# Second attention: output sums by fp32 matmuls with a 0/1 matrix, no group-loop operation with two SBUF operands

## The edit

The output sums are made on TensorE: a matrix gather (128 x 9, ones where the row modulo 32 is the column) is built once, and for each of the eight 128x128 blocks of a group one fp32 matmul with the block as the stationary operand and gather as the moving one takes the place of the transpose, and of VectorE's sum. The sums stay in PSUM, 16 columns apart; one reciprocal and one multiplication per group read them there, for both halves, where there were two of each and two reductions. There is one O job in a group, at 12, in place of two, at 12 and 17.25. The partial maxima are laid out as pairs in mx (filled once with MASKED), and one reduction with one SBUF operand into a new tile, top, joins them, in place of a tensor_tensor with two. ScalarE's two copies of the result signal once, after the second.

```diff
--- before.py
+++ after.py
@@ -1855,17 +1855,18 @@
         sb = lambda n, shape, dt=F32: c.sb(f"a1_{n}", shape, dt, ctx)
         sem = lambda n: c.sem(f"a1_{n}")
         prob = [sb(f"prob{kt}", [P, 2, S if kt < TB // 2 else BANK]) for kt in range(TB)]
-        mx, mrow = sb("mx", [P, 2, 2, TB]), sb("mrow", [TB, 2, P], F16)
+        mx, top, mrow = sb("mx", [P, 2, TB, 2]), sb("top", [P, 2, TB]), sb("mrow", [TB, 2, P], F16)
 
         o_sb = sb("o_sb", [P, 2, 2, J, P])
-        o_sum, o_inv = sb("o_sum", [P, 2, 2, J, ONE + 1]), sb("o_inv", [P, 2, 2, J])
+        gather, o_inv = sb("gather", [P, ONE + 1]), sb("o_inv", [P, 2, 2, J])
+        OUT_COLS = 16
 
         SC = [[(0, 0, P), (2, 0, 3 * P)], [(3, 0, BANK)], [(1, 0, 2 * P), (5, BANK, 6 * P)], [(4, 0, BANK)], [(5, 0, BANK)],
               [(4, BANK, 5 * P), (6, BANK, 7 * P)], [(6, 0, BANK)], [(7, 0, BANK)], [(7, BANK, S)]]
         NS, HALF = len(SC), TB // 2
 
 
-        PLACES = {"X": range(TB), "S": [-10, -10, -9.75, -9.25, -7.75, -7, -6.25, -6, -4.25], "M": [-3], "C": [6.25, 9.75], "O": [12, 17.25]}
+        PLACES = {"X": range(TB), "S": [-10, -10, -9.75, -9.25, -7.75, -7, -6.25, -6, -4.25], "M": [-3], "C": [6.25, 9.75], "O": [12]}
         PLAN = sorted(((kind, g, i) for g in range(G1) for kind in PLACES for i in range(len(PLACES[kind]))),
                       key=lambda job: TB * job[1] + PLACES[job[0]][job[2]])
         WORK = [job for job in PLAN if job[0] in "SMO"]
@@ -1874,8 +1875,9 @@
         s_made, scan_done, max_ready, m_made, mrow_ready = (sem(n) for n in ("s_made", "scan_done", "max_ready", "m_made", "mrow_ready"))
         max_set = [sem(f"max_set{i}") for i in range(2)]
         prob_zeroed, early_chosen = sem("prob_zeroed"), sem("early_chosen")
-        q_chosen, x_made, exp_done, ctx_made, o_ready, o_made, sum_ready, inv_ready, att_ready = (
-            sem(n) for n in ("q_chosen", "x_made", "exp_done", "ctx_made", "o_ready", "o_made", "sum_ready", "inv_ready", "att_ready"))
+        q_chosen, x_made, exp_done, ctx_made, o_ready, o_made, inv_ready, att_ready = (
+            sem(n) for n in ("q_chosen", "x_made", "exp_done", "ctx_made", "o_ready", "o_made", "inv_ready", "att_ready"))
+        mx_filled, gather_ready = sem("mx_filled"), sem("gather_ready")
 
 
         EARLY = 6
@@ -1887,6 +1889,10 @@
 
         def x_bank(n, half):
             return c.psum[:, 2 + 2 * (n % 2) + half, :]
+
+        def sums(g):
+
+            return work(("O", g, 0))[:, 0:2 * J * OUT_COLS].rearrange("p (h j m) -> p h j m", h=2, j=J)
 
         with nc.Block() as block:
             @block.sync
@@ -1903,7 +1909,7 @@
                     n = WORK.index(job)
                     if n >= EARLY + 2:
                         before = WORK[n - 2]
-                        pe.wait_ge({"S": scan_done, "M": mrow_ready, "O": sum_ready}[before[0]], COUNT[before])
+                        pe.wait_ge({"S": scan_done, "M": mrow_ready, "O": att_ready}[before[0]], COUNT[before])
 
                 def scan(g, i):
 
@@ -1925,7 +1931,7 @@
 
                     work_free(("M", g, 0))
                     pe.wait_ge(max_ready, g + 1)
-                    pe.transpose(work(("M", g, 0))[0:TB, 0:P], mx[:, g % 2, 0, :], c.ident[:, :]).then_inc(m_made, 1)
+                    pe.transpose(work(("M", g, 0))[0:TB, 0:P], top[:, g % 2, :], c.ident[:, :]).then_inc(m_made, 1)
 
                 def scores(g, kt):
 
@@ -1947,7 +1953,7 @@
 
                     pe.wait_ge(exp_done, TB * g + HALF * (part_ + 1))
                     if part_ == 0:
-                        wait(pe, o_ready, 2 * g)
+                        wait(pe, o_ready, g)
                     if g == 0:
                         pe.wait_ge(prob_zeroed, HALF - 1)
                     for half in ((1, 0) if part_ == 0 else (1,)):
@@ -1959,12 +1965,15 @@
                                              prob[kt][:, g % 2, b + a:b + BANK], start=(part_ == 0), stop=(part_ == 1 or half == 0))
                     last.then_inc(ctx_made, 1)
 
-                def outputs(g, half):
-
-                    work_free(("O", g, half))
-                    pe.wait_ge(o_ready, 2 * g + half + 1)
-                    for j in range(J):
-                        last = pe.transpose(work(("O", g, half))[:, j * P:(j + 1) * P], o_sb[:, g % 2, half, j, :], c.ident[:, :])
+                def outputs(g, _i):
+
+                    work_free(("O", g, 0))
+                    if g == 0:
+                        pe.wait_ge(gather_ready, 1)
+                    pe.wait_ge(o_ready, g + 1)
+                    for half in range(2):
+                        for j in range(J):
+                            last = pe.matmul(sums(g)[:, half, j, 0:ONE + 1], o_sb[:, g % 2, half, j, :], gather[:, :], start=True, stop=True)
                     last.then_inc(o_made, 1)
 
                 for kind, g, i in PLAN:
@@ -1985,10 +1994,11 @@
                 def output(g):
 
                     act.wait_ge(ctx_made, 2 * g + 2)
-                    wait(act, o_made, 2 * g - 2)
+                    wait(act, o_made, g - 1)
                     for half in range(2):
-                        act.activation(o_sb[:, g % 2, half, :, :].rearrange("p j (t r) -> p t j r", t=HALF),
-                                       c.psum[:, 6 + half, :].rearrange("p (t j r) -> p t j r", t=HALF, j=J), ACT.Copy).then_inc(o_ready, 1)
+                        last = act.activation(o_sb[:, g % 2, half, :, :].rearrange("p j (t r) -> p t j r", t=HALF),
+                                              c.psum[:, 6 + half, :].rearrange("p (t j r) -> p t j r", t=HALF, j=J), ACT.Copy)
+                    last.then_inc(o_ready, 1)
 
                 for g in range(G1):
                     for kt in range(TB):
@@ -1999,6 +2009,8 @@
 
             @block.gpsimd
             def _(pool):
+                pool.memset(mx[:, :, :, :], MASKED).then_inc(mx_filled, 1)
+                pool.wait_ge(mx_filled, 1)
                 for kt in range(1, HALF):
                     pool.memset(prob[kt][:, :, 0:kt * P], 0.0).then_inc(prob_zeroed, 1)
                 pool.wait_ge(prob_zeroed, HALF - 1)
@@ -2011,16 +2023,17 @@
                 def scan(g, i):
 
                     dve.wait_ge(s_made, NS * g + i + 1)
-                    if i == 0:
-                        wait(dve, m_made, g - 1)
+                    if g == 0 and i == 0:
+                        dve.wait_ge(mx_filled, 1)
                     col = 0
                     for t, a, e in SC[i]:
-                        last = dve.tensor_reduce(mx[:, g % 2, a // BANK, t:t + 1], work(("S", g, i))[:, col:col + e - a], AX.X, ALU.max)
+                        last = dve.tensor_reduce(mx[:, g % 2, t, a // BANK:a // BANK + 1], work(("S", g, i))[:, col:col + e - a], AX.X, ALU.max)
                         col += e - a
                     last.then_inc(scan_done, 1)
                     if i == NS - 1:
                         dve.wait_ge(scan_done, NS * (g + 1))
-                        dve.tensor_tensor(mx[:, g % 2, 0, HALF:TB], mx[:, g % 2, 0, HALF:TB], mx[:, g % 2, 1, HALF:TB], ALU.max).then_inc(max_ready, 1)
+                        wait(dve, m_made, g - 1)
+                        dve.tensor_reduce(top[:, g % 2, :], mx[:, g % 2, :, :], AX.X, ALU.max).then_inc(max_ready, 1)
 
                 def maxima(g, _i):
 
@@ -2028,25 +2041,20 @@
                     wait(dve, max_set[g % 2], 16 * (g // 2))
                     dve.tensor_copy(mrow[:, g % 2, :], work(("M", g, 0))[0:TB, 0:P]).then_inc(mrow_ready, 1)
 
-                def outputs(g, half):
-
-                    n = 2 * g + half
-                    dve.wait_ge(o_made, n + 1)
-                    dve.tensor_reduce(o_sum[:, g % 2, half, :, :],
-                                      work(("O", g, half)).rearrange("p (j q m) -> p j m q", j=J, m=R)[:, :, 0:ONE + 1, :],
-                                      AX.X, ALU.add).then_inc(sum_ready, 1)
-                    dve.wait_ge(sum_ready, n + 1)
-                    dve.reciprocal(o_inv[:, g % 2, half, :], o_sum[:, g % 2, half, :, ONE]).then_inc(inv_ready, 1)
-                    dve.wait_ge(inv_ready, n + 1)
-                    dve.tensor_tensor(att[:, half, g * J * HD1:(g + 1) * J * HD1].rearrange("p (j d) -> p j d", j=J),
-                                      o_sum[:, g % 2, half, :, 0:HD1], o_inv[:, g % 2, half, :].unsqueeze(2).broadcast_to([P, J, HD1]),
-                                      ALU.mult).then_inc(att_ready, 1)
-
+                def outputs(g, _i):
+
+                    dve.wait_ge(o_made, g + 1)
+                    dve.reciprocal(o_inv[:, g % 2, :, :], sums(g)[:, :, :, ONE]).then_inc(inv_ready, 1)
+                    dve.wait_ge(inv_ready, g + 1)
+                    dve.tensor_tensor(att[:, :, g * J * HD1:(g + 1) * J * HD1].rearrange("p h (j d) -> p h j d", j=J), sums(g)[:, :, :, 0:HD1],
+                                      o_inv[:, g % 2, :, :].unsqueeze(3).broadcast_to([P, 2, J, HD1]), ALU.mult).then_inc(att_ready, 1)
+
```

(3 more changed lines are left out.)

## The program it belongs to

```python
def _L1_attn_ref(x, wq, wk, wv, wo):
    # DIM 256, 32 query heads, 8 key/value heads, head size 8; 2 x 1024 tokens
    ...
    q = (x @ wq).reshape(b, s, N_HEADS, HEAD_DIM).transpose(0, 2, 1, 3)
    k = (x @ wk).reshape(b, s, N_KV_HEADS, HEAD_DIM).transpose(0, 2, 1, 3)
    v = (x @ wv).reshape(b, s, N_KV_HEADS, HEAD_DIM).transpose(0, 2, 1, 3)
    ...
    scores = jnp.einsum('bhqd,bhkd->bhqk', q, k) / HEAD_DIM ** 0.5
    causal = jnp.tril(jnp.ones((s, s), dtype=bool))
    scores = jnp.where(causal[None, None], scores, -jnp.inf)
    probs = jax.nn.softmax(scores, axis=-1)
    out = jnp.einsum('bhqk,bhkd->bhqd', probs, v)
    out = out.transpose(0, 2, 1, 3).reshape(b, s, DIM)
    return out @ wo
x = x + _layernorm(_L0_attn_ref(_layernorm(x), ...))
x = x + _layernorm(_L0_ffn_ref(_layernorm(x), ...))
x = x + _layernorm(_L1_attn_ref(_layernorm(x), L1_attn_wq, L1_attn_wk, L1_attn_wv, L1_attn_wo))
x = x + _layernorm(_L1_ffn_ref(_layernorm(x), ...))
```

## Where the time went without the edit

| | us |
|---|---|
| time, median of 3 (lowest, highest) | 706.32 (705.61, 707.3) |
| span of the profiled execution, core 5, the slowest | 705.3 |
| span of the loop on core 5, first scan matmul to last division | about 560.5 to 668.8 |

### Profiler output for the unedited kernel

One profiled execution on the slowest core, in us unless ns is written; L12 is line 12 of the kernel. 1 busy time (PEld: TensorE's weight loads), 2 busy tenths in 40 slices (PEclk: granted clock), 3 DMA queues, 4 the chain that ended last, 5 costly groups with the idle time before them and its releaser, 6 DMA issues. The chain is left out here.

```text
span 705.3 us, 15452 instructions; the slowest of 8 cores (692.4 to 705.3 us)
## 1 busy us (share of the span) xinstructions
PE 631.5 (90%) x5928; PEld 458.2 (65%) x5928; DVE 553.3 (78%) x1125; ACT 414.4 (59%) x882; POOL 322.5 (46%) x263
## 2 busy tenths in 40 slices
PE   6689999999999999999999999887896578499796
PEld 5447877877877877778777677665464433244395
DVE  6777888888888888988988888677868878777246
ACT  5476676676666767666666666554644425065532
POOL 1363645645645735645546456104904499400010
PEclk9899999999999999999999999999999769699989
DMA  8931131221221221221311212003100130000000
GB/s 249 249 84 37 48 77 36 57 68 34 66 69 31 69 68 30 70 54 32 83 36 49 47 31 46 1 1 84 34 1 8 55 133 2 0 1 2 1 1 16
DMA packets 25675, 36.32 MB, mean 51 GB/s; under 512 B 8129, under 2 KB 13826, under 8 KB 25602
## 3 DMA queue, kind: packets, MB, share of 16 engines
q1 hardware_dynamic: 25602, 35.33, 20.0%
HBM read 18.00 MB, written 0.26 MB: 26 GB/s over the span
## 5 line engine op out<-in xcount | busy, mean ns | idle before, releaser
L529 POOL TENSOR_TENSOR a_swp<-a_swp,a_sin 128x512 f32<-128x512 f32 x60 | 77.2, 1287 | 60.6 <-DMA a_swp<-a_lin 60.6
L980 DVE TENSOR_REDUCE a_nmax<-psum 128x1 f32<-128x1024 f32 (+7 forms) x128 | 95.6, 747 | 3.2 <-PE psum L646 3.2
L831 ACT ACTIVATE a_prob_big<-psum,a_nmax 128x1024 f32<-128x1024 f32 (+1 forms) x64 | 61.1, 954 | 59.9 <-DVE a_nmax L980 58.2
L533 POOL TENSOR_TENSOR a_rope<-a_swp,a_cosd 128x512 f32<-128x512 f32 x60 | 79.9, 1332 | 4.7
L974 DVE TENSOR_TENSOR a_pt_lo_big<-psum,a_pt_hi_big 128x512 f16<-128x512 f32 (+3 forms) x128 | 69.3, 582 | 11.9 <-ACT a_pt_hi_big L825 11.9
L673 PE MATMUL psum<-a_pt_hi_big,a_v_hi 128*128 128x128 f16 x416 | 73.0, 219 | 1.4 <-issue 1.0
L673 PE MATMUL psum<-a_pt_lo_big,a_v_hi 128*128 128x128 f16 x416 | 73.0, 219 | 0.0
L673 PE MATMUL psum<-a_pt_hi_big,a_v_lo 128*128 128x128 f16 x416 | 73.0, 219 | 0.0
L1983 ACT ACTIVATE a_prob<-psum 128x1024 f32<-128x1024 f32 (+3 forms) x64 | 39.3, 652 | 51.3 <-PE psum L1942 35.8
L645 PE MATMUL psum<-a_k_hi,a_q_hi 128*128 128x384 f16 (+1 forms) x192 | 63.3, 329 | 6.3 <-POOL a_q_lo L540 6.3
L540 POOL TENSOR_TENSOR a_q_lo<-a_rope,a_q_hi 128x512 f16<-128x512 f32 x30 | 34.8, 1161 | 71.3 <-ACT a_q_hi L800 71.3
(11 more groups left out here) (288 smaller groups left out, 1950.5 us busy)
## 6 DMA issues: line engine op xcount, KB each, us to landing
a_swp<-a_lin SPq DMA_DIRECT2D x124, 128.0 KB, 2.4
a_w_raw<-in_L_attn_Wqkv_dram SPq DMA_DIRECT2D x16, 384.0 KB, 3.5
a_wo_raw<-in_L_attn_Wo_dram SPq DMA_DIRECT2D x1, 2048.0 KB
f_raw<-in_L_ffn_w_dram SPq DMA_DIRECT2D x2, 704.0 KB, 6.3
x<-in_x_dram SPq DMA_DIRECT2D x2, 512.0 KB, 5.6
a_rope_tab<-in_rope_dram SPq DMA_DIRECT2D x2, 512.0 KB, 6.5
f_raw<-in_L_ffn_w_gate_dram SPq DMA_DIRECT2D x1, 1024.0 KB, 5.2
f_raw<-in_L_ffn_w_up_dram SPq DMA_DIRECT2D x1, 1024.0 KB, 7.7
```

Of the source, the lines that this page charges most:

```text
L529: eng.tensor_tensor(swapped_rows, swapped_rows, sin[:, ch * BANK:(ch + 1) * BANK], ALU.mult).then_inc(sin_done, 1)
L533: eng.tensor_tensor(turned_rows, swapped_rows, times_cos, ALU.add).then_inc(rope_ready, 1)
L831: act.activation(prob[p % 2][:, (p // 2) % 2, 0:BLOCKS[p] * P], scores_row(p), ACT.Exp, bias=nmax[:, b, p:p + 1], accum_out=rowsum[:, b, p ...
L980: dve.tensor_reduce(nmax[:, b, p:p + 1], scores_row(p), AX.X, ALU.max, negate=True).then_inc(max_done, 1)
```

## Forecast, written ahead of the run

TensorE sets the group pitch of 10.26 us and the slowest core the end: about 694 us without the waits, plus 1.0 us of time over span gives 695, plus 0.5 us net for the sums: 695.5 us, range 691.5 to 700.

## Timing with the edit

The edit cost 1.5% of the run time.

The changed kernel took 717.3 us, median of four runs (712.35 to 718.59), against 706.13 for the kernel before: a ratio of 1.0146, 95% interval 1.0114 to 1.0178. It is slower by 1.5%. The profiled execution was the fastest of the four, 712.35 us; in the other three the slowest core took 714.5, 716.5 and 716.8 us at a mean granted clock of 0.941, 0.934 and 0.934.

The account below looks back on a forecast made before the run.

Parts of the forecast that it names:

- VectorE's long wait: In the group loop, the two-SBUF-operand division, 12.13 us on core 5, and lower clock cost 12.9 us; expected gone.
- The end is set by the worst of eight cores: Stalled cores 1, 3 and 5 would end at 691 to 692.5 us; cores 4 and 7 set the end, about 694.
- The sums on TensorE: Second attention's group loop: sixteen weight loads in place of eight, up to 5 us over eight groups; +0.5 us net.
- the set-off: In each group, one job and its handover less and some 0.9 us less VectorE work give part of the loads back.
- The strongest way to the other side: Division with one SBUF operand held by GpSimd as before, sixteen loads add 0.6 us a group: about 711 us; slower 0.03.

## Looking back

### Why the prediction was wrong

The forecast was 695.5 us, faster; the kernel took 717.3, slower by 1.5%. The main cause is TensorE's clock: in the groups of the loop the single output job of nine-column matmuls is followed by stretches at half clock on every core, and the same kernel with 64 columns, with no such stretch between groups 2 and 7 (of 0 to 7), took 705.3 us. The second is the price of the additional weight loads. (Below, the pitch is the time from one group's maxima to the next, and the tail the time from the last group's maxima to the last division.) Of the 21.8 us between forecast and result, 1.3 lie between 695.5 and the 696.8 us with the waits removed and nothing else changed, 8.5 between that and 705.3, where the fp32 matmuls are added, and 12.0 between that and 717.3. As ratios to the kernel before, timed anew beside each, the three kernels stand at 0.988, 1.0007 and 1.0146; by these the last step is some 10 us.

- **VectorE's long wait: right.** The prediction said that the division with two SBUF operands stood still for 12 us on three cores while GpSimd worked SBUF to SBUF, that with at most one SBUF operand it would not, and that the end would then lie near 694 or 695 us. With that part of the change alone (the reciprocals in PSUM, and one reduction that joins the maxima) the kernel took 696.8 us, ratio 0.988 (0.986 to 0.990), and no division took more than 0.19 us although GpSimd's run of 12.6 us was still beside it. Its slowest cores ended at 694.2 to 695.3 us. The Trainium skill, page SBUF — State Buffer, section "Who interferes with whom", says that a VectorE instruction with two SBUF inputs contends with a GpSimd instruction that reads SBUF, and one with at most one such input, outside its two-port modes, does not; the runs agree.
- **The end is set by the worst of eight cores: right.** In one of the further executions of the kernel before no core was above 696.8 us, and it took 698.8 us; its usual time is about 7 us more. In the others at least one core is at 699.7 us or more, where the three held cores of the trace are at 703.7 to 705.3; that they were held by the same wait is inferred, since those executions have no trace.
- **The sums on TensorE: mis-sized.** The prediction took +0.5 us net: eight additional weight loads a group at 0.07 to 0.11 us, up to 5 us in all, against one job less and 0.9 us less VectorE work. The price of a load was right at its upper end: with the old transposes simply made twice the pitch of a group rose from 10.26 to 11.13 us, 0.109 us for each of the eight blocks. What failed is the set-off. TensorE is busy for 9.5 of 10 us in these groups and sets the pitch, so VectorE's relief gave at most 0.05 us, and joining the two jobs gave back only 0.16 to 0.20 us (with two jobs of fp32 matmuls the pitch was 11.08, with one job 10.92 with 64 columns and 10.88 with nine). The loop grew from 93.8 to 101.2 us, mean of the cores, with the 64-column matmuls: 7.4 us in place of 0.5, of which 3.3 in the five intervals between groups 2 and 7 (0.66 each, where the prediction had at most 0.6 before the set-off), 2.3 in the tail and 1.8 before group 2. That alone cancels the gain: 705.3 us, ratio 1.0007 (0.998 to 1.003). The additional loads by themselves cost less than the whole step: with the transposes made twice the kernel took 702.5 us, ratio 0.9951, some 5 us more than with them made once. The other 3 us or so up to 705.3 were not taken apart; the half clock in the tail on three cores is at most part of them.
- **TensorE's clock: left out altogether, and the main cause of the slower time.** In the changed kernel TensorE ran at 1.2 GHz for 6.8 to 20.5 us on every core between groups 2 and 7, in stretches of 3.4 or 6.8 us. Most begin 1.3 to 2.2 us behind an output job, some within it; a single one of 3.4 us makes a group 12.5 us instead of 10.9, and the longest group took 13.8. The loop is 107.7 us, 6.5 more than with the same matmuls widened to 64 columns, which take the same time on TensorE and showed no half clock in those groups; the whole kernel took 717.3 against 705.3 us. A longer gap in TensorE's work is not the reason: over the 4 us that begin just before the job it is busy for 3.49 us with nine columns and with 64. With nine columns in two jobs of 0.9 us instead of one of 1.8 the half clock was gone from those groups too (705.1 us). So it was seen there only where both stood together: nine columns, and all sixteen records in one run. What in them brings it down is not shown. Which groups are hit differs from core to core, and the worst core sets the time. In the executions that were only timed the slowest core took 12.7 us more than with 64 columns (715.9 against 703.2, means) and the average core 7.3 more (707.8 against 700.5), at a lower granted clock (0.936 against 0.958 on the slowest), which fits the same cause.

The strongest way to the other side that the prediction named, a division with one SBUF operand held as before, did not happen. It had the right second half, 0.6 us a group more on TensorE (measured: 0.62, 10.88 - 10.26), though that way as a whole did not come about: its 711 us had the wait in it. The chance given to slower, 0.03, was far too low because the clock wasn't among the ways. That the true time lies even above those 711 us has nothing to do with the reason given for them.

The Trainium skill, page TensorE: Matmul & The Clock Gate, section "What's actually happening" in Part 1, says that the throttled clock is the resting state and that activity releases it. The trace of the kernel before agrees: while its VectorE stood still TensorE was busy for 0.85 us of 12, and the clock sank to half for 13.7 us. But the profile's busy time did not announce the fall here: TensorE is shown 85 to 100% busy in the three microseconds of the nine-column job, 65% in the one behind it, and 100% at half clock, and with 64 columns, where the clock stayed, it was busy for the same share. The same page of the Trainium skill, Part 4, "PE-mode transpose", says that transposes do not count as busy for the clock in the same way; here sixteen of them a group, in two jobs of 0.93 us each, brought no half clock between groups 2 and 7 or in the tail.

What stays open: why one output job is followed by the low clock and the next one, with the same matmuls, is not. Numbers of columns between 9 and 64, and runs between eight and sixteen records, were not tried. Sixteen transposes in one run stand only at the end of the loop, where TensorE pauses behind them. That the clock stayed full between groups 2 and 7 rests on one traced execution of eight cores for each kernel. The executions that were only timed, of the 64-column kernel for one, show cores up to 704.2 us where the profiled one had at most 700.7; their slowest cores had a mean granted clock of 0.954 to 0.964 against 0.964, so part of it is low clock, at a place that no trace shows. Why the clock falls in the tail with fp32 matmuls in all three forms, and not with transposes, isn't known either. And why three cores were held through all six of GpSimd's instructions in the kernel before, and others for 1.7 to 1.9 us, isn't settled.

### What to carry to other kernels

A VectorE operation on two small SBUF operands is a risk beside GpSimd work that reads SBUF, and moving one operand to PSUM took it away without a longer pitch (10.26 us): with the joining of the maxima by a reduction that was the whole gain, 1.2%. Before reductions are moved to TensorE, count its weight loads in the stretch that it bounds (here 0.11 us for each, with fp32 blocks of 128x128 and 9, 64 or 128 columns behind them) and set nothing against them that another engine saves. And look at the granted clock after a run of matmuls with few columns: breaking up the run, or widening the moving operand where its time is that of the load anyhow, kept it at 2.4 GHz in the steady groups here, though not in the tail.

### What the runs showed of the hardware that was not expected

- TensorE can be fully busy in the profile and still lose its clock: sixteen fp32 records of nine columns in a row (1.8 us) were followed in some groups by 3.4 us at 1.2 GHz, at a cost of 1.63 us for the group (12.51 - 10.88); the same records with 64 columns (also 1.8 us, and the same 3.49 us busy in the 4 us around them) were not, between groups 2 and 7. In the tail of the loop 64 columns lost the clock too, on three cores of eight.
- A fp32 matmul with a 128x128 stationary block takes two records, each with a load: one every 0.113 us with nine columns (1.81 / 16), 0.114 with 64 (1.83 / 16). A transpose of the same block takes one record, 0.116 us (0.93 / 8) in a run of eight, its load shown as 0.14 us against 0.19.
- A held VectorE instruction can wait for more than the GpSimd instruction that it meets: 12.13 to 13.11 us on three cores of the kernel before, to the end of a run of six subtractions of 2.1 us each. The page SBUF — State Buffer of the Trainium skill, section "SBUF: two separate sides", has the loser blocked while the winner's instruction lasts; on three cores of the kernel before it was six in a row, on the others about one at most (1.65 to 2.2 us).
